# Q projections, folded FFN weights and context transposes dealt out over the last K tile and the first Q period of a linear attention layer

### Which function is being tuned?

```python
xn = _layernorm(x)
q = (xn @ Wq + bq).reshape(b, n, H, DH)          # H = 16, DH = 64
k = (xn @ Wk + bk).reshape(b, n, H, DH)
v = (xn @ Wv + bv).reshape(b, n, H, DH)
q_prime = exp(einsum('bnhd,df->bnhf', q, wq_feat))   # F = 256
k_prime = exp(einsum('bnhd,df->bnhf', k, wk_feat))
k_sum = k_prime.sum(axis=1)
D_inv = 1.0 / (einsum('bnhf,bhf->bnh', q_prime, k_sum) + 1e-06)
context = einsum('bnhf,bnhd->bhfd', k_prime, v)
out = einsum('bnhf,bhfd,bnh->bnhd', q_prime, context, D_inv)
attn = out.reshape(b, n, H * DH) @ Wproj + bproj
base = einsum('bsd,od->bso', xn, W) + b
correction = einsum('bsr,or->bso', einsum('bsd,dr->bsr', xn, V_r), C)   # r = 32
x = x + attn + base + correction
```

### What does the change do?

The three one-time jobs and Q of tile 1 (`"n"`) are put in one list with Q of tile 0 (`"g"`). A small group (a fold `"F"` of one matmul, or a transpose group `"T"` of four) is placed inside a large one, after its second and its fifth matmul, in the bank that the large one doesn't use. The list is dealt out: groups g0 to g3 with T0 to T3 over the 32 steps of the last K tile (48 instructions), g4 to g7, T4 to T7, all 16 folds and n0 to n7 over the 32 steps of the first Q period (128 instructions). The four last context matmul groups move behind the first Q features. The DMA program issues the loads of normalised tiles 2 and 3 ahead of those of x tiles 0 and 1, which wait for the folds.

```diff
+MANY = {"g": 8, "n": 8, "T": 4, "F": 1}
+BETWEEN = {("g", 2): [("T", 0), ("T", 1)], ("g", 3): [("T", 2), ("T", 3)],
+           ("g", 4): [("T", 4), ("T", 5)], ("g", 5): [("T", 6), ("T", 7)],
+           ("g", 6): [("F", 0), ("F", 1)], ("g", 7): [("F", 2), ("F", 3)],
+           ("n", 0): [("F", 4), ("F", 5)], ("n", 1): [("F", 6), ("F", 7)],
+           ("n", 2): [("F", 8), ("F", 9)], ("n", 3): [("F", 10), ("F", 11)],
+           ("n", 4): [("F", 12)], ("n", 5): [("F", 13)], ("n", 6): [("F", 14)],
+           ("n", 7): [("F", 15)]}
+
+def chunk_ops(kind, i):
+    bank = (i if kind == "g" else 8 + i) % 2
+    out = []
+    for k in range(8):
+        for at, small in zip((2, 5), BETWEEN.get((kind, i), [])):
+            if k == at:
+                out += [(*small, j, 1 - bank) for j in range(MANY[small[0]])]
+        out.append((kind, i, k, bank))
+    return out
+
+def middle_steps():
+    first = [op for i in range(4) for op in chunk_ops("g", i)]
+    second = [op for i in range(4, 8) for op in chunk_ops("g", i)]
+    second += [op for i in range(8) for op in chunk_ops("n", i)]
+    return [ops[len(ops) * j // 32:len(ops) * (j + 1) // 32]
+            for ops in (first, second) for j in range(32)]
...
 # TensorE
+            def middle(kind, i, k, bank):
+                if k == 0:
+                    if kind == "g" and i < 2:
+                        pe.wait_ge(v_va, 8 * NT - 1 + i)
+                    else:
+                        pe.wait_ge(v_dn, bank_before(kind, i))
...
-            for i in range(36):
+            for i in range(32):
                 n = 32 * (NT - 1) + i
-                if i < 32 and i % 4 == 0:
+                if i % 4 == 0:
                     k_features(n // 4)
...
+                for op in middle_steps()[i]:
+                    middle(*op)
                 context(n)
-            for p in range(NC):
-                pe.wait_ge(v_dn, 24 + p - 1)
-                pe.wait_ge(v_cx, 8 * (NT - 1) + p + 1)
-                for j in range(4):
-                    mm = pe.transpose(...)
-                mm.then_inc(p_dn, 1)
...
                         if u % 4 == 0:
                             q_features(m // 4)
-                        for k in range(dense_before(s, u), dense_before(s, u + 1)):
-                            dense(s, k)
+                        if s == 0:
+                            for op in middle_steps()[32 + u]:
+                                middle(*op)
+                            if u < 4:
+                                context(32 * NT + u)
+                        else:
+                            for k in range(dense_before(s, u), dense_before(s, u + 1)):
+                                dense(s, k)
...
 # VectorE
             for s in range(NT + 1):
                 for u in range(32):
-                    if s < NT:
+                    if s == 0:
+                        for kind, g, k, bank in middle_steps()[32 + u]:
+                            if k == MANY[kind] - 1:
+                                middle_out(kind, g, bank)
+                        if u == 3:
+                            context_out(8 * NT - 1)
+                    elif s < NT:
                         for g, kind, oc in groups_ending(s, u):
                             dense_out(s, g, kind, oc)
...
 # ScalarE, q_exp
                 if m < 8:
-                    if m == 0:
-                        ac.wait_ge(p_cx, 32 * NT)
+                    ac.wait_ge(p_cx, 32 * NT - 7 + m)
```

More of the change, by code:

```diff
@@ L18, with middle_order, middle_index, bank_before @@
 NC = 8
+MANY = {"g": 8, "n": 8, "T": 4, "F": 1}
+BETWEEN = {("g", 2): [("T", 0), ("T", 1)], ("g", 3): [("T", 2), ("T", 3)],
[6 rows of a table added]
+def chunk_ops(kind, i):
[13 more added lines that the diff above has]
+            for ops in (first, second) for j in range(32)]
+def middle_order():
+    return [(kind, i, bank) for ops in middle_steps() for kind, i, k, bank in ops
+            if k == MANY[kind] - 1]
+def middle_index(kind, i):
+    return [g[:2] for g in middle_order()].index((kind, i))
+def bank_before(kind, i):
+    order = middle_order()
+    at = middle_index(kind, i)
+    return max([j + 1 for j in range(at) if order[j][2] == order[at][2]], default=0)
 def dense_groups(s):
@@ L324, in pool_program @@
             xn_tile(1)
[L325 to L328, removed]
             gp.wait_ge(p_cx, 32 * NT)
@@ L331, in pool_program @@
             xn_tile(3)
+            gp.wait_ge(v_dn, middle_index("F", 7) + 1)
+            x_tile(0)
+            gp.wait_ge(v_dn, middle_index("F", 15) + 1)
+            x_tile(1)
             for s in range(1, NT):
@@ L446, in tensor_program, with q_matmul @@
                         context(n)
[L450 to L455, removed]
+            def q_matmul(t, oc, dc, bank):
+                if dc == 0 and oc == 0:
+                    if t == 0:
+                        pe.wait_ge(wq_in, 16)
+                    pe.wait_ge(xn_in[t % 4], 16 * (t // 4 + 1))
+                mm = pe.matmul(A[bank][:], W3[:, dc, 128 * oc:128 * (oc + 1)],
                                xn2[t % 4][:, dc, :], start=(dc == 0), stop=(dc == 7))
@@ L458, in q_matmul @@
                     mm.then_inc(p_dn, 1)
-            for i in range(36):
+            def middle(kind, i, k, bank):
[4 more added lines that the diff above has]
+                        pe.wait_ge(v_dn, bank_before(kind, i))
+                if kind in "gn":
+                    q_matmul(0 if kind == "g" else 1, i, k, bank)
+                    return
+                if kind == "F":
+                    if i == 0:
+                        pe.wait_ge(low_in, 16)
+                    pe.matmul(A[bank][:], low[:, 128 * (i // 2):128 * (i // 2 + 1)],
+                              low[:, 1024 + 512 * (i % 2):1536 + 512 * (i % 2)],
+                              start=True, stop=True).then_inc(p_dn, 1)
+                    return
+                if k == 0:
+                    pe.wait_ge(v_cx, 8 * (NT - 1) + i + 1)
+                mm = pe.transpose(A[bank][:].bitcast(BF16)[:, 128 * k:128 * (k + 1)],
+                                  ctxB[:, 512 * i + 128 * k:512 * i + 128 * (k + 1)], idn)
+                if k == 3:
+                    mm.then_inc(p_dn, 1)
@@ L484, in tensor_program @@
-                context(n)
-            for p in range(NC):
-                pe.wait_ge(v_dn, 24 + p - 1)
-                pe.wait_ge(v_cx, 8 * (NT - 1) + p + 1)
-                for j in range(4):
-                    mm = pe.transpose(A[p % 2][:].bitcast(BF16)[:, 128 * j:128 * (j + 1)],
-                                      ctxB[:, 512 * p + 128 * j:512 * p + 128 * (j + 1)], idn)
-                mm.then_inc(p_dn, 1)
+                for op in middle_steps()[i]:
+                    middle(*op)
@@ L494, in q_features @@
+                context(n)
             def q_features(P):
                 s, p = P // 8, P % 8
-                pe.wait_ge(v_dn, (p + 1) if s == 0 else dense_base(s - 1) + p + 1)
+                if s < 2:
+                    pe.wait_ge(v_dn, middle_index("gn"[s], p) + 1)
+                else:
+                    pe.wait_ge(v_dn, dense_base(s - 1) + p + 1)
                 if P >= 1:
                     pe.wait_ge(a_qp, 4 * P)
+                else:
+                    pe.wait_ge(a_kp, 32 * NT)
@@ L515, in numerator @@
                     pe.wait_ge(v_y, H - 1)
+                elif fc == 0:
+                    pe.wait_ge(v_cx, 8 * NT - 1 + H)
+                if H < 16 and m % 4 == 0:
+                    pe.wait_ge(v_dn, middle_index("T", h // 2) + 1)
                 pe.wait_ge(a_qp, m + 1)
@@ L532, in dense @@
                 if kind == "q":
-                    q_matmul(s + 1, oc, i, D_)
+                    if i == 0:
+                        pe.wait_ge(v_dn, D_ - 1)
+                    q_matmul(s + 1, oc, i, D_ % 2)
                     return
@@ L556, in tensor_program @@
                             q_features(m // 4)
-                        for k in range(dense_before(s, u), dense_before(s, u + 1)):
-                            dense(s, k)
+                        if s == 0:
[3 more added lines that the diff above has]
+                                context(32 * NT + u)
+                        else:
+                            for k in range(dense_before(s, u), dense_before(s, u + 1)):
+                                dense(s, k)
                     if m >= 4 and m - 4 < 32 * NT:
-                        if m == 4:
-                            pe.wait_ge(v_dn, 32)
                         numerator(m - 4)
@@ L723, in vector_program @@
                     mean_row(3)
[L725 to L734, removed]
-                                     ALU.add).then_inc(v_dn, 1)
[L736 to L749, removed]
+            def middle_out(kind, i, bank):
+                D_ = middle_index(kind, i)
+                ve.wait_ge(p_dn, D_ + 1)
+                if kind == "T":
+                    ve.tensor_copy(ctxF[:, 512 * i:512 * (i + 1)],
```

(25 more changed lines are left out.)

### Where does the old version spend its time?

How to read it: one execution, slowest core, us unless ns; L and a number is a source line. 1 busy time by engine, 2 the same in 40 slices (tenths; PEclk the granted TensorE clock), 3 DMA queues, 4 the chain that set the end, 5 groups by cost and what they waited for, 6 DMA issues and landing times.

```text
span 1605.5 us, 27878 instructions; the slowest of 8 cores (1595.2 to 1605.5 us)
## 1 busy us (share of the span) xinstructions
PE 1532.8 (95%) x8304; PEld 695.9 (43%) x8304; DVE 798.0 (50%) x1389; ACT 947.2 (59%) x1721; POOL 63.7 (4%) x82
## 2 busy tenths in 40 slices
PE   4867999999999999998999999999999999999998
PEld 2433555555555555542344444444444444444333
DVE  4454766666666665254443444344434443444332
ACT  4424555555555555546766666666666666666671
POOL 2000000000000000000000000000000000000000
PEclk9888999999999999998999999999999999999999
DMA  9938544444444444225031333133313331332121
GB/s 174 261 94 185 158 145 145 146 145 145 145 145 145 145 145 145 52 55 157 14 118 54 112 112 118 54 111 112 119 53 112 112 118 54 112 112 92 53 93 66
DMA packets 71837, 186.05 MB, mean 116 GB/s; under 512 B 8432, under 2 KB 16624, under 8 KB 69904
## 3 DMA queue, kind: packets, MB, share of 16 engines
q1 hardware_dynamic: 43408, 108.09, 21.3%
q0 software_dynamic: 28288, 76.19, 17.4%
HBM read 142.95 MB, written 50.39 MB: 120 GB/s over the span
## 4 chain that ended last, share of the span: by engine, by line
PE 89%; DMA 3%; DVE 3%; ACT 2%; issue 2%; SPq 0%; ACTq 0%; DVEq 0%
PE ps L541 14%; PE ps L546 14%; PE ps L410 13%; PE ps L455 13%; PE ps L403 12%; PE ps L377 7%; PE ps L517 6%; PE ps L504 4%; PE ps L355 4%; DMA rows_scratch<-rr 2%; ACT kp L881 1%; DMA xtok<-x_rows 1%; ACT rb L891 1%; DVE stat L579 1%; DVE stat L663 1%
## 5 line engine op out<-in xcount | busy, mean ns | idle before, releaser
L819 ACT ACTIVATE kp<-ps 128x512 bf16<-128x512 f32 x512 | 271.4, 598 | 210.6 <-PE ps L355 210.5
L760 DVE TENSOR_TENSOR vaug<-ps,rb 64x512 bf16<-64x512 f32 x256 | 175.8, 687 | 274.0 <-ACT rb L896 273.3
L410 PE MATMUL ps<-W,xn 128*128 128x512 bf16 x1024 | 264.8, 384 | 16.8 <-DVE vaug L629 16.8
L891 ACT ACTIVATE rb<-ps 64x512 f32<-64x512 f32 x256 | 151.2, 591 | 216.2 <-PE ps L517 215.5
L881 ACT ACTIVATE kp<-ps 128x512 bf16<-128x512 f32 x512 | 264.4, 604 | 13.0 <-PE ps L504 9.9
L403 PE MATMUL ps<-xn,W 128*128 128x512 bf16 x1024 | 263.6, 383 | 0.4 <-DVE xn L680 0.4
L546 PE MATMUL ps<-vaug,W 128*128 128x512 bf16 x1024 | 262.4, 380 | 0.0
L377 PE MATMUL ps<-kp,vaug 128*128 128x256 bf16 x1024 | 199.6, 278 | 8.7 <-DVE ctxacc L644 8.7
L517 PE MATMUL ps<-kp,xtok 128*128 128x512 bf16 x512 | 193.5, 380 | 12.6 <-DVE vaug L760 12.6
L896 ACT ACTIVATE rb<-rb 64x512 f32<-64x512 f32 x256 | 160.9, 628 | 39.4 <-ACT rb L891 3.0
L783 DVE SCALAR_TENSOR_TENSOR ctxacc<-ps,bsum_sb,xb 128x512 f32<-128x512 f32 x128 | 96.2, 751 | 150.7 <-PE ps L546 150.7
(11 more groups left out here) (60 smaller groups left out, 994.7 us busy)
## 6 DMA issues: line engine op xcount, KB each, us to landing
xb<-xT POOLq DMA_DIRECT2D x16, 2048.0 KB, 14.6
outT<-ctxacc SPq DMA_DIRECT2D x128, 256.0 KB, 2.0
xtok<-x_rows SPq DMA_DIRECT2D x14, 2048.0 KB, 12.9
xb<-xT SPq DMA_DIRECT2D x28, 1024.0 KB, 18.5
xn_scratch<-xn POOLq DMA_DIRECT2D x32, 512.0 KB, 6.0
xn<-xn_scratch POOLq DMA_DIRECT2D x8, 1024.0 KB, 10.4
vaug<-xn_scratch POOLq DMA_DIRECT2D x8, 1024.0 KB, 9.8
rb<-rows_scratch SPq DMA_DIRECT2D x14, 512.0 KB, 6.4
```

Source lines behind the costliest of these rows:

```text
L410: mm = pe.matmul(A[g % 2][:], xnb[s % 2][:, dc, 128 * tc:128 * (tc + 1)], W2[:, dc, 512 * vh:512 * (vh + 1)], start=(dc == 0), stop=(dc == 7))
L760: ve.tensor_mul(yT[t % 2][sl, h // 2, :], NUM[H % 2][sl, :], rb[sl, 2 + (H // 2) % 2, :]).then_inc(v_y, 1)
L819: ac.activation(kp[n % 8][:], KF[n % 4][:], AF.Exp).then_inc(a_kp, 1)
L891: ac.activation(rb[o:o + 64, (H // 2) % 2, :], NUM[H % 2][64 - o:128 - o, :], AF.Ln, bias=1e-6).then_inc(a_ln, 1)
```

### How long did it take before?

| | us |
|---|---|
| median of 3 runs (lowest, highest) | 1602.6 (1601.5, 1606.3) |
| the profiled execution, its time | 1607.0 |
| its span on the slowest core (core 1) | 1605.5 |
| spans of the eight cores | 1595.2 to 1605.5 |
| PE busy | 1532.8 (95%) |
| ACT busy | 947.2 (59%) |
| DVE busy | 798.0 (50%) |
| chain that ended last: PE's share | 89% |

### What happened to the run time?

Change in run time: -0.54%.

| | before | after |
|---|---|---|
| median of 6 runs, us | 1603.0 (1600.0 to 1607.5) | 1594.8 (1594.4 to 1595.8) |
| ratio, with 95% interval | | 0.9946 (0.993 to 0.9962) |
| last K tile, first K feature to first Q feature, by core, us | 40.4 to 45.7 | 22.4 on every core |
| first Q period, to the first feature of the second, us | 34.4 to 35.5 | 46.7 on every core |
| both together | 75.8 to 80.7 | 69.1 |

The kernel is 8.2 us faster, 0.5%. Some executions, of the kernel before and of some experiments, took 2 to 18% longer, with a lower granted clock on the cores of one die or both; the medians and ratios in this text leave them out.

A forecast was written before the change was run, and what follows sets the result against it. TensorE was taken to bound the kernel nearly everywhere, but not the changed stretch. There 45.6 would become 23 and 34.4 about 44, so 80 becomes 67, 13 us less: 1590 us, range 1582 to 1598.

The forecast's parts named there:

- The K tile falls to ScalarE's loop of 2.74 us per head pair, 23 us with the hand-over: Last K tile: eight loops from features over four exps to next features, 22 us, plus 1 for hand-over, instead of 45.6.
- The first Q period has room for the moved matmuls, up to ScalarE's 4.87 us per pair: First Q period: TensorE waits 1.1 us per head pair for VectorE's outputs and pairs come every 4.87 us, leaving room.
- TensorE then has about 4.6 us of work per pair, just under ScalarE's 4.87: First Q period: with 32 large matmuls, 16 folds and 16 transposes added, TensorE's work per pair stays under ScalarE's pace.
- The folds cost 1 to 1.5 us per pair, and the period becomes 44 us: First Q period: small groups waiting for VectorE to empty their bank cost this where folds stand; 34.4 becomes about 44.
- VectorE waits in order for ScalarE ahead of the output multiplies: First Q period: VectorE waits for ScalarE before each output multiply, so banks are emptied late; within the 1 to 1.5 us.
- The slower outcome: First Q period: blocked VectorE holds both banks, TensorE idles and loses clock; 69 us, kernel near 1614; slower, chance 0.03.
- 13 us less on a core with the long half-clock stretch, some 10 on the others: Last K tile plus first Q period: 80 becomes 67; some 10 less on a core with a short half-clock stretch.

### Why the prediction came out as it did

The prediction said 1590 us, with 1582 to 1598 as its range. The measured time is 1594.8, inside it: the direction is right, the gain 8.2 us where 12.6 were forecast from 1602.6. The gain of the last K tile was foreseen nearly to the size; the price of the folds in the first Q period was put too low, and the clock's share of the gain too high. Main cause of the outcome: the last K tile, relieved of its 16 folds, half of its Q groups and the transposes behind it, went from 40.4 to 45.7 us to 22.4 us, a gain of 18 to 23 us, and the first Q period, which took this work, grew from 34.4 to 35.5 us to 46.7 us, a loss of 11 to 12. With the folds alone put back into the last K tile, that tile took 38.6 to 41.1 us, the Q period 38.0, and the kernel as long as before (ratio 1.000, 0.9988 to 1.0012).

- **The K tile falls to ScalarE's loop of 2.74 us per head pair, 23 us with the hand-over.** Right in size: 22.4 us, pairs every 2.7 to 3.0 us, granted clock 1.00. ScalarE isn't the only bound: in the first three pairs TensorE worked without a stop for 2.82 us, just over that loop.
- **The first Q period has room for the moved matmuls, up to ScalarE's 4.87 us per pair.** Right for the large matmuls and transposes: with the folds left out, the period took 37.0 us, at 4.6 to 4.9 us per pair from the third on.
- **TensorE then has about 4.6 us of work per pair, just under ScalarE's 4.87.** Too low: starts in the traces give 4.6 when a fold is put at the 0.216 us of a large matmul, but a fold took 0.4 us. That makes some 5 us per pair on the average, and 5.4 in a pair with three folds and 17 other matmuls of 512 columns, which took 6.2 (estimates from starts). So folds lengthen the period even where no bank has to be waited for.
- **The folds cost 1 to 1.5 us per pair, and the period becomes 44 us.** This is the term that was too small: 46.7 us, with 6.1 to 7.1 us per pair. The folds cost 9.7 us together: 5.0 are TensorE's own time for them (16 times 0.31 from a fold to the next start), and 5.2 it stood before them, 0.09 before each even where no bank was awaited; some 0.5 less was lost elsewhere. The wait was named rightly, as small groups that need their bank emptied by VectorE within a few matmuls, but the folds' own time was put at nothing, as lying under ScalarE's pace, and of the wait only a part was seen: besides VectorE's add after each fold, the large group's own emptying stands ahead of the first fold. In one round of eight large matmuls and two folds the first fold came 1.40 us after the last matmul of the group before, the second 1.45 after the first, and the next large group 1.3 after that. The round took 3.8 us with 3.0 of TensorE's work in it. With the add of each fold cut from 512 to 64 columns alone the period took 46.2 us, with the folds placed two and one matmuls later in their group alone 47.0, with both 43.4. That is still 6.4 us over the 37.0 without folds, as much as 16 folds of 0.4 us; that it is made of them alone is an estimate.
- **VectorE waits in order for ScalarE ahead of the output multiplies.** A minor part. With these multiplies a step later VectorE's wait for ScalarE was gone, 4.8 us before, and the period took 46.4 us instead of 46.7. The slower outcome built on this wait, with the clock falling in the Q period, did not come: the clock was 1.00 there.
- **13 us less on a core with the long half-clock stretch, some 10 on the others.** Measured over the last K tile and the first Q period: 10.9 to 11.6 and 6.7 to 6.9. Of the first 2 us are missing, from the 2.7 by which the Q period came out longer, less 0.6 that the K tile gave more than forecast. On the others 3 are missing: those 2 again, and a difference between cores of 4.2 to 4.9 us where 3 was assumed. The prediction then took the gain of the cores with the long half clock for the whole kernel (13 us, to 1590). But the profiled execution, 1607.0 us with three such cores, was a long one; the median was 1603.0, and executions of 1600.2 to 1603.1 us had no core with a mean clock below 0.983.

### What carries over to other kernels?

When small accumulation groups share two banks with large ones, add up the hand-overs of a bank per round (last matmul to next first matmul in it, here 1.3 to 1.45 us) and set the sum against the matmuls of that round; both the reading time and the distance from the last group have to fit, and one of them alone gained next to nothing here (0.5 us and -0.3, both 3.3). Price a small matmul by its start-to-start time among its neighbours, not by its columns: the folds took 0.4 us each where 0.216 was assumed. Dealing out one-time work pays where another engine sets the pace, up to that engine's pace: 32 large matmuls, 16 transposes and four context groups moved into the Q period for 1.5 to 2.6 us. A clock that falls on some cores only is part of the time before; a change that takes it away gains a different amount on each core, and the kernel's gain lies between.

### What did the runs show of the hardware?

A matmul on 32 partitions costs TensorE more than its columns. Between starts there are 0.216 us for 128 partitions and 512 columns, but 0.31 from a fold to the next matmul (731.91 to 732.22 us in the kernel after, core 7), and another 0.09 before a fold that waits for nothing (from 736.17 to 736.48, with adds cut and folds later). The weight loads (PEld) there show where it goes; L523 is a fold, L503 a large matmul, L577 a numerator:

```profile
731.88 0.09 PEld L523 LDWEIGHTS ps<-low_sb 32*128 32x128 bf16 x1 [0.58 <-issue]
732.21 0.10 PEld L503 LDWEIGHTS ps<-xn,W 128*128 128x128 bf16 x1 [0.24 <-issue]
732.23 0.10 PEld L577 LDWEIGHTS ps<-kp,xtok 128*128 128x128 bf16 x1
```

The load of L577, between two matmuls of full height, starts at 732.23, 0.21 us ahead of its matmul at 732.44. The load of the fold starts 0.03 us ahead of it, and the load after it 0.01 us ahead of its matmul. That fold waited for its bank; the one at 736.48, with adds cut and folds later, waited for nothing, and its load starts with it:

```profile
736.48 0.09 PEld L525 LDWEIGHTS ps<-low_sb 32*128 32x128 bf16 x1 [0.42 <-issue]
```

Between matmuls of 128 and of 32 rows the loads are not hidden in these rows. The Trainium skill, in "TensorE: Matmul & The Clock Gate", section "LDWEIGHTS (loading the stationary operand)", says that a load of 32 rows takes as long as one of 128, and the trace agrees (0.09 and 0.10 us). The table of the same page, in "Why this matters for your kernels", has a single matmul of 32 rows take the same time as one of 128. The trace agrees for the record of the matmul itself (0.37 us against 0.38), but not for what it costs among matmuls of full height, with 0.31 us to the next start against 0.216.

The half clock is not bound to one order of instructions. Before the change three cores of eight ran the second half of the last K tile at 0.50 and the others did not, with the same program. The other five fell to half clock too, but only for some 3 us at the start of the Q period (core 3 has 0.66 from 725 to 730 us), after TensorE had stood 0.45 to 0.62 us between the transposes. With the folds mixed among full-height matmuls in that tile the mean fell to 0.78 over its last 16 us on core 0 and was 0.96 over the tile on core 4. With them in the Q period it stayed at 1.00, though TensorE stopped often there too. The Trainium skill, in the same page, section "A second HAM failure mode: psum-queue depth-cycling" (HAM is its name for what gates this clock), describes a clock that goes to and fro when TensorE stands for short times between groups; the K tile with folds agrees with that, the Q period does not. What in the K tile brings it down, the folds or their company of half-height features and short context matmuls, was not separated.
